# First shift in two pieces, the second part's maxima in threes, and shift products earlier, in the second layer's cross attention

**Trace summary.** How to read it: one execution, slowest core, us unless ns; L and a number is a source line. 1 busy time by engine, 2 the same in 40 slices (tenths; PEclk the granted TensorE clock), 3 DMA queues, 4 the chain that set the end, 5 groups by cost and what they waited for, 6 DMA issues and landing times.

```text
span 214.2 us, 4055 instructions; the slowest of 8 cores (212.3 to 214.2 us)
## 1 busy us (share of the span) xinstructions
PE 192.0 (90%) x1670; PEld 154.0 (72%) x1670; DVE 115.4 (54%) x215; ACT 113.7 (53%) x190; POOL 59.8 (28%) x77
## 2 busy tenths in 40 slices
PE   0498979899999999999999999999789959977895
PEld 0485967678788789888877976886447647756794
DVE  4039777798676566741233458259854762750031
ACT  2046367397787775687965643523133424455432
POOL 7600067974224423223550431233000000000010
PEclk9999999999999999999999999999955995999999
DMA  4999950000000000000000000000000000000000
GB/s 100 309 301 318 269 188 0 6 0 2 0 3 0 0 0 3 0 0 0 0 5 0 0 0 3 0 3 2 0 0 3 0 3 0 3 3 3 0 3 12
DMA packets 3458, 8.25 MB, mean 39 GB/s; under 512 B 784, under 2 KB 1296, under 8 KB 3440
## 3 DMA queue, kind: packets, MB, share of 16 engines
q1 hardware_dynamic: 3152, 7.92, 12.5%
q10 hardware_dynamic: 288, 0.08, 0.2%
HBM read 7.93 MB, written 0.07 MB: 37 GB/s over the span
## 4 chain that ended last, share of the span: by engine, by line
PE 75%; DVE 13%; ACT 4%; issue 4%; DMA 3%; POOL 1%; ACTq 0%; DVEq 0%; POOLq 0%
PE ps L1138 7%; PE ps L1036 5%; PE ps L606 4%; PE ps L599 4%; PE ps L653 4%; PE ps L655 4%; PE ps L600 4%; PE ps L654 4%; PE ps L660 4%; DVE pmax L1085 4%; PE ps L518 3%; DMA cols<-in_cols 3%; DVE pmax L538 3%; ACT pT L623 3%; PE ps L348 3%
## 5 line engine op out<-in xcount | busy, mean ns | idle before, releaser
L633 POOL TENSOR_TENSOR p_lo<-pT,p_hi 125x448 fp32r<-125x448 f32 x20 | 23.8, 1191 | 40.9 <-ACT p_hi L629 40.9
L623 ACT ACTIVATE pT<-ps 125x2016 f32<-125x2016 f32 (+1 forms) x12 | 20.0, 1664 | 27.5 <-PE ps L1138 27.5
L614 ACT ACTIVATE pT<-ps 125x448 f32<-125x448 f32 x48 | 26.1, 544 | 13.6 <-PE ps L606 12.6
L629 ACT CAST p_hi<-pT 125x448 fp32r<-125x448 f32 x48 | 27.2, 568 | 1.4
L1070 DVE TENSOR_REDUCE pmax<-ps 112x1 f32<-112x500 f32 x30 | 19.1, 674 | 14.7 <-PE ps L1036 14.7
L319 POOL TENSOR_TENSOR rstd<-var,neg_half 128x1 f32<-128x1 f32 x6 | 3.3, 556 | 83.0 <-DVE var L301 83.0
L545 DVE TENSOR_REDUCE pmax<-ps 128x1 f32<-128x500 f32 x30 | 19.9, 676 | 11.7 <-PE ps L518 11.6
L633 DVE TENSOR_TENSOR p_lo<-pT,p_hi 125x448 fp32r<-125x448 f32 x28 | 18.4, 659 | 12.3 <-ACT p_hi L629 11.9
L1138 PE MATMUL ps<-q_bd,k_t 32*125 32x168 f32 (+1 forms) x288 | 16.1, 362 | 2.6 <-ACT pT L623 1.5
L599 PE MATMUL ps<-q_lo,c_hi 96*125 96x448 f32 x48 | 18.2, 380 | 0.0
L653 PE MATMUL ps<-p_hi,cv_hi 125*97 125x448 f32 x48 | 17.7, 370 | 0.1
(11 more groups left out here) (185 smaller groups left out, 365.4 us busy)
## 6 DMA issues: line engine op xcount, KB each, us to landing
ctxa<-in_ctx SPq DMA_DIRECT2D x2, 594.0 KB, 11.3
full<-in_full SPq DMA_DIRECT2D x1, 541.0 KB, 13.4
sa_wq<-in_sa_wq SPq DMA_DIRECT2D x1, 512.0 KB, 6.4
sa_wk<-in_sa_wk SPq DMA_DIRECT2D x1, 512.0 KB, 7.8
sa_wv<-in_sa_wv SPq DMA_DIRECT2D x1, 512.0 KB, 8.7
sa_wo<-in_sa_wo SPq DMA_DIRECT2D x1, 512.0 KB, 10.1
ca_wq<-in_ca_wq SPq DMA_DIRECT2D x1, 512.0 KB, 15.0
ca_wo<-in_ca_wo SPq DMA_DIRECT2D x1, 512.0 KB, 17.7
```

The lines of the kernel that those rows point to most:

```text
L614: act.activation(pT[g % DEPTH], ps[0:KP, 2 + g % 3, 0:HS], ACT.Exp, scale=scale).then_inc(sem(n + ".p"), 1)
L623: act.activation(pT_step[p % 2][:, 0:ROW_TILES * cols_].rearrange("p (k r x) -> p r k x", k=STEP_CHUNKS, r=ROW_TILES), ps[0:KP, SCORE_BANK ...
L629: act.copy(p_hi[g % DEPTH][:, :], pT[g % DEPTH][:, :]).then_inc(sem("ca0.ph"), 1)
L633: eng.tensor_tensor(p_lo[g % DEPTH][:, :], pT[g % DEPTH][:, :], p_hi[g % DEPTH][:, :].bitcast(F32), ALU.subtract).then_inc(sem("ca0" + sig ...
```

**Timings so far.**

| what | before |
|---|---|
| device time, median of 3 (lowest to highest) | 216.38 us (216.15 to 216.43) |
| the profiled execution's own time; its span | 215.98 us; 214.2 us |
| mean granted TensorE clock of the eight cores | 0.960 to 0.968 |
| PE, DVE, ACT, POOL busy | 90%, 54%, 53%, 28% |
| exp of one step, parts 1 and 2; part 3 (L623) | 1.85 us; 1.29 us |
| two maxima on VectorE, one after the other (L1070) | 1.26 us |
| nine double maxima of the first part (L1085), from 144.02 us | 10.05 us |
| two negations (L1099) | 0.27 us |
| step starts (L1138), part 1 | 156.63, 161.42, 166.38, 169.70 us |
| step starts, part 2 | 176.31, 181.70, 185.53, 188.64 us |
| step starts, part 3 | 193.05, 195.37, 197.70, 200.26 us |

**Task.**

```python
h = _layernorm(x, ln2_w, ln2_b)
q = (h @ q_w + q_b).reshape(B, T, H, HD).transpose(0, 2, 1, 3)
k = (enc @ k_w + k_b).reshape(B, S, H, HD).transpose(0, 2, 1, 3)
v = (enc @ v_w + v_b).reshape(B, S, H, HD).transpose(0, 2, 1, 3)
attn = jnp.einsum('bhtd,bhsd->bhts', q, k) * scale
attn = jnp.where(enc_mask[:, None, None, :], neg, attn)
attn = jax.nn.softmax(attn, axis=-1)
ca = jnp.einsum('bhts,bhsd->bhtd', attn, v).transpose(0, 2, 1, 3).reshape(B, T, C)
x = x + ca @ out_w + out_b
```

**Patch.** The first part's shift is done in two pieces: the negation, products and addition of head pairs 0 and 1 after the seventh and eighth of the nine double maxima, on bank 2, those of pair 2 after the last, on bank 3; six zero products (`keep_clock_pe`, 128 columns each, L292) stand between. The second part's maxima go in groups of three on banks 0, 1 and 7, and all are placed by the end of the third step; the third part's stay in pairs on banks 0 and 1, and end one step sooner in the new places. The second part's shift products are issued within the value products of step 2, the third part's after the scores of step 7 and ahead of the value products of step 6. The helper is unchanged:

```diff
@@ -55,7 +55,7 @@
 
 
 MAX_AT = {12: (1, 1, 1, 1, 2, 1, 1, 2, 1, 1, 0, 0), 9: (1, 1, 1, 1, 1, 1, 1, 1, 1, 0, 0, 0)}
-LN_CLOCK, PAIR_CLOCK = 8, 2
+LN_CLOCK, PAIR_CLOCK, FIRST_CLOCK = 8, 2, 6
 AHEAD = 3
 LAG = 3
 DEPTH = LAG + 1
@@ -102,7 +102,7 @@
 
 def pieces(layer, u):
 
-    return sum(maxima(layer, k) + 1 for k in range(u))
+    return sum(maxima(layer, k) + 1 for k in range(u)) - (layer == 1 and u > 0)
 
 
 
@@ -682,6 +682,8 @@
                         mm = value_pe(pe, bank, t, 0, u, c, t, probs_of(c, t), c == 0, False)
                     else:
                         mm = value_pe(pe, bank, t, 0, t // 2, c, 6 + t % 2, probs_of(c, t), c == 0, c == NC - 1)
+            if n == STEPS - 2:
+                shift1_pe(pe, 1)
             if u < B:
                 for c in chunks:
                     for i in range(2):
@@ -848,12 +850,12 @@
             for p in range(PARTS * STEPS):
                 u, s = p // STEPS, p % STEPS
                 scores1_step_pe(pe, p)
-                maxima1_pair_pe(pe, slots_at(p)[0])
+                maxima1_slot_pe(pe, slots_at(p)[0])
+                if p == 2 * STEPS - 1:
+                    shift1_pe(pe, 2)
                 if p >= 1:
                     value_step_pe(pe, p - 1)
-                maxima1_pair_pe(pe, slots_at(p)[1])
-                if s == STEPS - 1 and u + 1 < PARTS:
-                    shift1_pe(pe, u + 1)
+                maxima1_slot_pe(pe, slots_at(p)[1])
                 if p == PICKS_AT:
                     pick_pe(pe, 0)
             value_step_pe(pe, PARTS * STEPS - 1)
@@ -911,13 +913,12 @@
                 heads0_cross_dve(dve, j)
 
         def cross1_dve(dve):
-            maxima1_pair_dve(dve, 0)
+            maxima1_slot_dve(dve, 0)
             for p in range(PARTS * STEPS):
                 u, s = p // STEPS, p % STEPS
                 for slot in slots_at(p):
-                    maxima1_pair_dve(dve, slot)
+                    maxima1_slot_dve(dve, slot)
                 if s == STEPS - 1 and u + 1 < PARTS:
-                    negated1_dve(dve, u + 1)
                     shift1_dve(dve, u + 1)
             picked_dve(dve, 0)
             picked_dve(dve, 1)
@@ -1036,38 +1037,38 @@
             pe.matmul(ps[0:QT, bank, 0:BLK], part(q_r, u)[half(j), pair * QT:(pair + 1) * QT],
                       k_r[half(j), u, k * BLK:(k + 1) * BLK], start=True, stop=True).then_inc(sem("ca1.piece"), 1)
 
-        SLOTS = (maxima(1, 1) + maxima(1, 2)) // 2
-        SLOTS_AT = ((1, 2), (3, 4), (5, 6), (7, 8), (9, 10), (11, 12), (13, None), (14, None))
+        SLOTS_AT = ((1, 2), (None, 3), (4, 5), (None, None), (6, 7), (8, 9), (10, 11))
+        THREES = maxima(1, 1) // 3
+        MAXIMA_BANKS = ((), (0, 1, 7), (0, 1))
 
         def slots_at(p):
             return SLOTS_AT[p] if p < len(SLOTS_AT) else (None, None)
 
-        def pair1(slot):
-
-            u, first = (1, 0) if slot < maxima(1, 1) // 2 else (2, maxima(1, 1) // 2)
-            for i in (2 * (slot - first), 2 * (slot - first) + 1):
-                yield u, i
-
-        def maxima1_pair_pe(pe, slot):
+        def of_slot(slot):
+
+            u, n, first = (1, 3, 3 * slot) if slot < THREES else (2, 2, 2 * (slot - THREES))
+            for i in range(first, first + n):
+                yield u, i, MAXIMA_BANKS[u][i % n]
+
+        def maxima1_slot_pe(pe, slot):
 
             if slot is None:
                 return
-            for u, i in pair1(slot):
-                g = pieces(1, u) + i
+            for u, i, bank in of_slot(slot):
+                g, banks = pieces(1, u) + i, len(MAXIMA_BANKS[u])
                 if i == 0:
                     pe.wait_ge(*upto("ca1.qr", u + 2))
                     pe.wait_ge(*upto("keys.r", NB * (u + 1)))
-                pe.wait_ge(*upto("ca1.free", g - 1))
-                maximum1_pe(pe, u, i, g % 2)
-
-        def maxima1_pair_dve(dve, slot):
+                pe.wait_ge(*upto("ca1.free", max(pieces(1, u), g - banks + 1)))
+                maximum1_pe(pe, u, i, bank)
+
+        def maxima1_slot_dve(dve, slot):
             if slot is None:
                 return
-            for u, i in pair1(slot):
+            for u, i, bank in of_slot(slot):
                 j, pair, k, t = piece1(u, i)
-                g = pieces(1, u) + i
-                dve.wait_ge(*upto("ca1.piece", g + 1))
-                dve.tensor_reduce(pmax[0:QT, u % B, t, k:k + 1], ps[0:QT, g % 2, 0:BLK], AX.X, ALU.max
+                dve.wait_ge(*upto("ca1.piece", pieces(1, u) + i + 1))
+                dve.tensor_reduce(pmax[0:QT, u % B, t, k:k + 1], ps[0:QT, bank, 0:BLK], AX.X, ALU.max
                                   ).then_inc(sem("ca1.free"), 1)
 
         def first_pair1_pe(pe, k):
@@ -1078,44 +1079,69 @@
                 maximum1_pe(pe, 0, i, FIRST_BANKS[k % 2] + i % 2)
 
         def first_maxima1_dve(dve):
+
             for k in range(maxima(1, 0) // 2):
                 bank = FIRST_BANKS[k % 2]
                 j, pair, block_, t = piece1(0, 2 * k)
                 dve.wait_ge(*upto("ca1.piece", 2 * k + 2))
                 dve.tensor_reduce(pmax[0:QT, 0, t:t + 4:3, block_], ps[0:QT, bank:bank + 2, 0:BLK], AX.X, ALU.max
                                   ).then_inc(sem("ca1.free"), 2)
-
-        def negated1_dve(dve, u):
+                if k == 2 * NB:
+                    dve.wait_ge(*upto("floors", 1))
+                    dve.wait_ge(*upto("n4_zero", 1))
+                    dve.wait_ge(*upto("ca1.free", 4 * NB))
+                    negated1_dve(dve, 0, slice(0, 2))
+                if k == 2 * NB + 1:
+                    first_shift1_dve(dve, 0, slice(0, 2))
+            dve.wait_ge(*upto("ca1.free", maxima(1, 0)))
+            negated1_dve(dve, 0, slice(2, 3))
+            first_shift1_dve(dve, 1, slice(2, 3))
+
+        def negated1_dve(dve, u, pairs):
 
             n = TILE_HEADS[u]
-            dve.wait_ge(*upto("ca1.free", pieces(1, u) + maxima(1, u)))
-            if u > 0:
-                dve.wait_ge(*upto("ca1.piece", pieces(1, u)))
-            else:
-                dve.wait_ge(*upto("floors", 1))
-                dve.wait_ge(*upto("n4_zero", 1))
-            to = n4[0:QT, 0:n, :].rearrange("p i (j t z) -> p t j i z", j=2, t=2)
+            to = n4[0:QT, pairs, :].rearrange("p i (j t z) -> p t j i z", j=2, t=2)
             for t in range(2):
                 dve.tensor_reduce(to[:, t, :, :, 0],
-                                  pmax[0:QT, u % B, 0:2 * n, 0:NB + 1].rearrange("p (j i) k -> p j i k", j=2),
+                                  pmax[0:QT, u % B, 0:2 * n, 0:NB + 1].rearrange("p (j i) k -> p j i k", j=2)[:, :, pairs, :],
                                   AX.X, ALU.max, negate=True).then_inc(sem("ca1.neg"), 1)
 
+        def shift_products_pe(pe, bank, pairs):
+
+            for pair in range(pairs.start, pairs.stop):
+                mm = pe.matmul(ps[:, bank, pair * QT:(pair + 1) * QT], n4[0:QT, pair, :], ident[0:QT, 0:QT],
+                               start=True, stop=True)
+            return mm
+
+        def first_shift1_pe(pe, i, pairs):
+
+            pe.wait_ge(*upto("ca1.neg", 2 * i + 2))
+            shift_products_pe(pe, 2 + i, pairs).then_inc(sem("first_shift.rows"), 1)
+
+        def first_shift1_dve(dve, i, pairs):
+            of = slice(pairs.start * QT, pairs.stop * QT)
+            dve.wait_ge(*upto("first_shift.rows", i + 1))
+            dve.wait_ge(*upto("ca1.qb", 1))
+            dve.tensor_tensor(part(q_full, 0)[:, of], ps[:, 2 + i, of], part(q_base, 0)[:, of], ALU.add
+                              ).then_inc(sem("first_shift.q"), 1)
+
         def shift1_pe(pe, u):
 
             g = pieces(1, u) + maxima(1, u)
-            pe.wait_ge(*upto("ca1.neg", 2 * u + 2))
-            pe.wait_ge(*upto("ca1.free", g - 1))
-            for pair in range(TILE_HEADS[u]):
-                mm = pe.matmul(ps[:, g % 2, pair * QT:(pair + 1) * QT], n4[0:QT, pair, :], ident[0:QT, 0:QT],
-                               start=True, stop=True)
-            mm.then_inc(sem("ca1.piece"), 1)
+            pe.wait_ge(*upto("ca1.neg", 2 * u + 4))
+            shift_products_pe(pe, 0, slice(0, TILE_HEADS[u])).then_inc(sem("ca1.piece"), 1)
 
         def shift1_dve(dve, u):
 
             g = pieces(1, u) + maxima(1, u)
+            dve.wait_ge(*upto("ca1.free", g))
+            dve.wait_ge(*upto("first_shift.rows", 2))
+            if u == 2:
+                dve.wait_ge(*upto("ca1.piece", pieces(1, u)))
+            negated1_dve(dve, u, slice(0, TILE_HEADS[u]))
             dve.wait_ge(*upto("ca1.piece", g + 1))
             dve.wait_ge(*upto("ca1.qb", u + 1))
-            dve.tensor_tensor(part(q_full, u), ps[:, g % 2, 0:TILE_HEADS[u] * QT], part(q_base, u), ALU.add
+            dve.tensor_tensor(part(q_full, u), ps[:, 0, 0:TILE_HEADS[u] * QT], part(q_base, u), ALU.add
                               ).then_inc(sem("ca1.free"), 1)
 
         def row_tile(r):
@@ -1127,8 +1153,10 @@
             width = TILE_HEADS[u] * S
```

(13 more changed lines are left out.)

**Effect.** Faster: a run takes 3.9% less time than it did.

The kernel after takes 208.01 us in the median of its four runs, the kernel before 216.41 us, so 8.4 us less. One of the four took 224.61 us, with one die at a lower clock, a slower state that single runs of other kernels here show too; the ratio, 0.961 with a 95% interval of 0.959 to 0.963, is that of the other three (207.74 to 208.12 us). The profiled execution took 207.91 us; its slowest core, core 7, has a span of 206.1 us.

The account below looks back on a forecast made before the run. The prediction took TensorE, for much of the time at half clock, to bound the kernel from the first shift on. Gains of 5.1 us up to step 4 and 3.5 us after, 8.6 in all, less 0.3, gave 208.1 us (206.5 to 211.6).

Parts of the forecast that it names:

- A short gap at the first shift keeps the clock: First shift: zero products (about 1.2 us) and the first piece leave no gap over about 0.9 us; clock stays up.
- No sooner start of step 0: Ahead of step 0: last double maximum ends about 1.2 us later, what follows is smaller; start at 156.85 us against 156.63.
- The first four steps at full clock: Steps 0 to 3: about 3.95, 3.2, 3.5 and 3.7 us; step 4 starts at 171.2 us, not 176.31: 5.1 us gained.
- The four steps of the second part: Steps 4 to 7: 13.2 us to the third part, against 16.74 before: 3.5 us more gained.
- The size of the whole: Whole kernel: 8.6 us gained in all, less 0.3 us for waits unseen, to 208.1 us; the tail stays.
- waits unseen: Whole kernel: 0.3 us taken off the gain for waits that the forecast couldn't see.
- A weak step: Gaps of about half a microsecond before 188.64 and 193.05 showed no fall of the clock; the clock was expected to stay up.
- The rival forecast: Clock falls at the new gaps, second part's reduces hold TensorE up, both parts at half clock: about 217.2 us; slower: chance 0.04.
- The milder rival: Clock falls at the first shift alone, leaving some 5 us of gain: about 211.5 us; no chance of its own given.

**Why the prediction was right.**

The forecast was 208.1 us, within 206.5 to 211.6; the kernel takes 208.01 us against 216.41 before, a ratio of 0.961 (0.959 to 0.963). The mechanism that it names, a full clock from the first shift on and a shorter order of the steps, is what the runs show. The start of step 0 was forecast the wrong way, and the gap lengths that it took as safe were not a sound rule.

The main cause of the shorter time is TensorE's clock. In the kernel before, TensorE stood idle for 1.39 us before the first shift's products and 1.64 us before the second's, and the granted clock then halved: it was 0.65 in the mean from step 0 up to step 3, and 0.81 from step 4 up to step 8, on core 4. (The twelve steps of this stage are counted from 0, four to each part of the queries.) With zero products put into those waits and into those of step 0, and the old order kept, all eight cores kept the full clock and the kernel took 211.01 us against 216.06: 5.1 of the 8.4 us. The other 3.3 us are the order at full clock: from that kernel to the kernel after, step 3 falls from 6.30 to 3.37 us and steps 4 to 7 from 14.13 to 13.10, for 0.62 us more in steps 0 to 2. The two overlap: the order alone, with the first shift whole and without zero products, took 211.13 us (4.9 us less than the kernel before), as it also takes away the second fall of the clock.

- *A short gap at the first shift keeps the clock.* Right for this kernel: the gap had been put at 0.9 us at most and is 0.50, with a granted clock of 1.00. It is shorter than allowed for in part because the zero products took 1.52 us, not about 1.2. Without the six zero products the gap was 1.95 us, the clock fell, and the kernel took 211.36 us.
- *No sooner start of step 0.* A miss: put at 156.85 us, measured 156.34 on core 4, where the kernel before had 156.63. The last double maximum ends 0.9 us later, put at 1.2. What follows it up to step 0 takes 1.36 us, against 2.56 before, and part of that is the clock: the two maximum products ahead of step 0 took 1.43 us at half clock before. The old order with zero products at the first shift starts step 0 just as soon, 12.3 us after the first double maximum. With the first shift whole in the new order, step 0 starts 0.26 us sooner still, so the two pieces shorten nothing.
- *The first four steps at full clock.* Put at 3.95, 3.2, 3.5 and 3.7 us, measured 3.95, 3.11, 3.88 and 3.37. Step 2 takes two groups of three behind VectorE and costs 0.4 us more; step 3 costs 0.3 us less, as the second shift's addition runs beside the last value products. The sum, put at 14.35 us, was 14.31.
- *The four steps of the second part.* Put at 13.2 us, measured 13.10, against 16.74 before; the stretch behind takes 21.15 us, as before.
- *The size of the whole.* Core 4, from which the forecast was made, gains 9.3 us, against a forecast of 8.6 less 0.3 for waits unseen. The missing 1.0 us are the sooner start of step 0 (0.5), these 0.3, and about 0.2 in the steps and in rounding. But core 4 was one of three cores held up longest before; five cores gain 8.0 to 8.1 us up to step 8. And the slowest core is another one now, which reached this stage 1.2 us later in that run, so between the slowest cores the gain is 8.1 us. The miss of 1.0 us one way and this difference of 1.2 us the other way cancel: that the time was met to 0.1 us is luck.
- *A weak step.* Gaps of about half a microsecond were taken as safe because two of them showed no fall. In the old order with zero products at both shifts, a gap of 0.77 us in step 0 was followed by the half clock on five cores and not on three, with the same instructions. With zero products at the first shift alone, the unfilled wait at the second was followed by a fall on five cores, where it was 1.47 to 1.65 us, and by none on three, where it was 1.33 to 1.37 us. The kernel after has no such gap in step 0, since the six products for the maxima, at VectorE's pace, spread over it. Its margin is thin, though: with the first shift whole in the new order, two or three of the eight cores lost the clock in each of four runs (10 of 32 in all), against none of 24 in the kernel after, though TensorE had less idle time there: 0.16 us against 0.50 in the 4.18 us ahead of step 0, and much the same in that step (0.46 and 0.44 us). So a rule on single gaps doesn't hold, and why the two pieces keep the clock stays open.

The Trainium skill, "TensorE: Matmul & The Clock Gate", section "What's actually happening", says that the clock is set by how busy TensorE has been recently, and that the window it is judged in is "free-running". The five cores and the three that ran the same instructions with the same gap of 0.77 us agree with that, though no run here shows that the moment at which a core comes to the gap decides.

The rival forecast, slower at 217.2 us with the clock fallen in both parts, did not come: even with both the zero products and the pieces out, the clock fell in the first part only, and the kernel took 211.13 us. The milder rival, a fall at the first shift alone, had been put at about 211.5 us; with the zero products taken out that fall came, and the kernel took 211.36 us.

**What to carry to other kernels.**

Look at the granted clock of each stage, not at its mean over the span: a mean of 0.96 hid two stretches at half clock that cost 5.1 us of 216. Fill the waits ahead of a stage that TensorE bounds, the short ones in its first step too (four more products there brought 212.88 to 211.01 us). Then read all cores and several runs, as the same kernel can lose the clock on five cores and keep it on three, and as one kernel with every long wait filled still lost it on two or three. Where work can be ordered so that the wait doesn't arise, as with the second shift, that gives both the wait and the clock, and needs no zero products.

**What the runs showed of the hardware.**

- In the kernel before, after gaps of 1.39 and 1.64 us on TensorE, the granted clock fell to 0.50 on all eight cores; after gaps of 0.46, 0.55 and 0.70 us, later in the same kernel, on none. In the old order with zero products, a gap of 0.77 us within the first step was followed by a fall on five cores of eight with both shifts filled, and on six of eight with the first alone filled. In that last kernel a wait of 1.33 to 1.37 us at the second shift was followed by no fall on three cores. With the first shift whole in the new order the clock fell on two cores of the profiled run with no more than 0.46 us of idle time in all of the step in which it fell. A fall costs much more than its gap: with both shifts filled, the five cores started step 8 2.7 us later than the other three.
- Six fp32 zero products of 128 columns are twelve instructions of TensorE and took 1.5 us. With six of them in each of the two long waits and four in the first step, the clock stayed at full speed on all eight cores, in the old order of the work.
- The start of the same stage differs by 1.8 to 2.7 us between the cores of one run, and the order of the cores changes from run to run. That is a quarter of this change's effect: a difference between two spans is read from one core against itself, counted from an instruction ahead of the change.
